# Layer 1's edge sum in a graph network: message rows gathered per block of edges into a ring, and taken by a slot number

### What is the reference?

```python
all_msg = jnp.einsum('nf,rfo->rno', h, weight)          # 16 relations
msg = all_msg[rel_type, src] * norm
gate = jax.nn.sigmoid(all_gate[rel_type, src])[:, None]
agg = jax.ops.segment_sum(msg * gate, dst, num_segments=n_nodes)
x = x + jax.nn.relu(agg)
```

### Which lines change?

`setup` makes two more tables: the number of the block that each step uses, as a slot number in a ring of 64 (block number modulo 64) and as the count of blocks that must be there (block number plus 1). The row numbers in `msg_table` are now made once per block, turned on TensorE, and written to HBM (`index_dram`); the field `IDX1` of the edges is gone, and one field fewer is gathered and turned.

`relation_edges` loads all 784 columns of row numbers at its start. GpSimd gathers once per block, 784 times, into a ring of 64 blocks; from block 64 on, each gather waits until the sums that may use its slot are done. SyncE counts each group of 8 gathers that has landed into one semaphore. TensorE reads 9 numbers per batch into registers (8 slots, one count), waits until that many blocks are there, and takes its right-hand operand at the slot in the register. VectorE no longer converts row numbers or copies the fields of a batch.

```diff
-FIELDS = 6
-LOC, SRC, IDX1, W0, W1, TAIL = range(FIELDS)
+FIELDS = 5
+LOC, SRC, W0, W1, TAIL = range(FIELDS)
+RING = 64
...
                 link(nc.vector.reduce_sum(tile_of[:, :], passed[:, :, :], AX.X))
                 link(nc.vector.tensor_tensor(blockf[:, :], step_no[:, :], tile_of[:, :], ALU.subtract))
                 nc.vector.tensor_scalar_min(block_of[:, :], blockf[:, :], float(NB - 1)).then_inc(s["steps_ready"], 1)
+                link(nc.vector.tensor_scalar_min(blockf[:, :], blockf[:, :], float(NB - 1)))
+                nc.vector.tensor_scalar_add(block1[:, :], blockf[:, :], 1.0)
+                link(nc.vector.tensor_scalar(lap[:, :], blockf[:, :], 1.0 / RING, (RING - 1) / (2.0 * RING), ALU.mult, ALU.subtract))
+                link(nc.vector.tensor_scalar_add(lap[:, :], lap[:, :], MAGIC))
+                link(nc.vector.tensor_scalar_add(lap[:, :], lap[:, :], -MAGIC))
+                nc.vector.scalar_tensor_tensor(slot[:, :], lap[:, :], -float(RING), blockf[:, :], ALU.mult, ALU.add).then_inc(s["slots_set"], 1)
                 link(nc.vector.tensor_scalar_mul(tile_base[:, :], tile_of[:, :], float(P)))
+                for k in (1, 2):
+                    dve.wait_ge(loaded[k], 32)
+                nc.vector.scalar_tensor_tensor(index_f, raw[0:NBP, 2, :], float(NP), raw[0:NBP, 1, :], ALU.mult, ALU.add).then_inc(s["index_made"], 1)
                 dve.wait_ge(s["tile_t"], 1)
-                nc.vector.tensor_copy(tile_i[:, :], pc[0:SC, 256:256 + P]).then_inc(s["tile_c"], 1)
+                nc.vector.tensor_copy(tile_i[:, :, :].rearrange("c k p -> c (k p)"), pc[0:SC, P:4 * P]).then_inc(s["tile_c"], 1)
...
@@ -347,6 +365,13 @@
                         variance(i // TC + 1)
                     if i % TC == 5 and i // TC + 1 < NT // TC:
                         scales(i // TC + 1)
+                    if i in (4, 5):
+                        half = i - 4
+                        some = slice(4 * half, min(BP, 4 * half + 4))
+                        n = some.stop - some.start
+                        dve.wait_ge(s["index_turned"], half + 1)
+                        nc.vector.tensor_copy(index_b[:, :].rearrange("e (p j) -> e j p", j=BP)[:, some, :],
+                                              ps[half][:, 0:n * NBP].rearrange("e (j p) -> e j p", j=n)).then_inc(s["index_set"], 1)
                     if i == CONVERT:
                         dve.wait_ge(s["rows_in"], SC * 16)
                         nc.vector.tensor_copy(dstf[:, :, :], got[:, :, 0, :]).then_inc(s["by_step"], 1)
...
@@ -409,13 +432,23 @@
                 pe.wait_ge(s["counts_in"], 1)
                 nc.tensor.matmul(pc[:, 0:NT - 1], t["ones"][0:NBP, :], count[0:NBP, :], start=True, stop=True).then_inc(s["counted"], 1)
                 pe.wait_ge(s["steps_ready"], 1)
-                nc.tensor.transpose(pc[0:SC, 256:256 + P], tile_of[:, :], t["ident"][:, :]).then_inc(s["tile_t"], 1)
+                pe.wait_ge(s["slots_set"], 1)
+                nc.tensor.transpose(pc[0:SC, P:2 * P], tile_of[:, :], t["ident"][:, :])
+                nc.tensor.transpose(pc[0:SC, 2 * P:3 * P], slot[:, :], t["ident"][:, :])
+                nc.tensor.transpose(pc[0:SC, 3 * P:4 * P], block1[:, :], t["ident"][:, :]).then_inc(s["tile_t"], 1)
                 pe.wait_ge(s["w_in"], 16)
                 turn(0)
                 for i in range(NT):
                     if i + 1 < NT:
                         turn(i + 1)
                     multiply(i)
+                    if i in (2, 3):
+                        pe.wait_ge(s["index_made"], 1)
+                        half = i - 2
+                        for j in range(4 * half, min(BP, 4 * half + 4)):
+                            last = nc.tensor.transpose(ps[half][:, (j - 4 * half) * NBP:(j - 4 * half + 1) * NBP], index_f[:, j * P:(j + 1) * P],
+                                                       t["ident"][0:NBP, 0:NBP])
+                        last.then_inc(s["index_turned"], 1)
                     if i in turns:
                         turn_edges(*turns[i])
                     if i in (SPLIT, SPLIT + 1):
...
@@ -1233,65 +1266,67 @@
 def relation_edges(nc, t, ins):
-    name = "e1_"
+    AHEAD = RING // G
     ctx = ExitStack()
     with ctx:
         def sb(n, shape, dt=F32):
-            return ctx.enter_context(nc.sbuf_tensor(name + n, shape, dt))
-        sem = ctx.enter_context(semaphores(nc, name))
-        U = 4
-        stage = sb("stage", [P, 2, G, FIELDS])
+            return ctx.enter_context(nc.sbuf_tensor("e1_" + n, shape, dt))
+        sem = ctx.enter_context(semaphores(nc, "e1_"))
         S = sb("S", [P, 2, G, P])
-        index = sb("index", [P, U, G], I32)
-        rows = sb("rows", [P, U, G, F])
-        p_sum = [ctx.enter_context(nc.psum_tensor(name + f"psum{i}", [P, 2, F], F32)) for i in range(4)]
-        p_col = ctx.enter_context(nc.psum_tensor(name + "pcol", [P, 512], F32))
-        gathered = [[sem(f"gathered{u}_{g}") for g in range(G)] for u in range(U)]
-        staged, pace, indexed, made, sum_done, zeroed, added = (
-            sem(n) for n in ("staged", "pace", "indexed", "made", "sum_done", "zeroed", "added"))
+        index = sb("index", [P, NB], I32)
+        rows = sb("rows", [P, RING, F])
+        p_sum = [ctx.enter_context(nc.psum_tensor(f"e1_psum{i}", [P, 2, F], F32)) for i in range(4)]
+        p_col = ctx.enter_context(nc.psum_tensor("e1_pcol", [P, 512], F32))
+        gathered = [sem(f"gathered{k}") for k in range(AHEAD)]
+        index_in, ready, pace, made, sum_done, zeroed, added = (
+            sem(n) for n in ("index_in", "ready", "pace", "made", "sum_done", "zeroed", "added"))
         with nc.Block() as block:
+            @block.sync
+            def _(sp):
+                sp.dma_start(index[:, :], t["index_dram"]).then_inc(index_in, 16)
+                for j in range(NB // G):
+                    sp.wait_ge(gathered[j % AHEAD], 16 * G * (j // AHEAD + 1))
+                    sp.sem_inc(ready, G)
             @block.gpsimd
             def _(pool):
-                def batch(it, u):
-                    b = it * U + u
-                    pool.wait_ge(indexed, b + 1)
-                    freed(pool, sum_done, (b - (U - 1)) * 4)
+                pool.wait_ge(index_in, 16)
+                for j in range(NB // G):
                     pool.sem_inc(pace, 1)
-                    for g in range(G):
-                        nc.gpsimd.indirect_dma_start(rows[:, u, g, :], None, t["msg_table"][:, :],
-                                                     bass.IndirectOffsetOnAxis(ap=index[:, u, g:g + 1], axis=0)).then_inc(gathered[u][g], 16)
-                batches(pool, batch, U)
+                    for b in range(j * G, (j + 1) * G):
+                        if b >= RING:
+                            pool.wait_ge(sum_done, (b - RING + NT - 1) // 2 + 1)
+                        nc.gpsimd.indirect_dma_start(rows[:, b % RING, :], None, t["msg_table"][:, :],
+                                                     bass.IndirectOffsetOnAxis(ap=index[:, b:b + 1], axis=0)).then_inc(gathered[j % AHEAD], 16)
             @block.vector
             def _(dve):
-                def look_up(it, u):
-                    for g in range(G):
-                        freed(dve, gathered[u][g], it * 16)
-                    nc.vector.tensor_copy(index[:, u, :], t["edges"][:, span((it * U + u) * G, G), IDX1]).then_inc(indexed, 1)
-                def one_hot(it, u):
-                    b = it * U + u
-                    nc.vector.tensor_copy(stage[:, u % 2, :, :], t["edges"][:, span(b * G, G), :]).then_inc(staged, 1)
-                    dve.wait_ge(staged, b + 1)
+                def one_hot(b):
+                    if b >= NBAT:
+                        return
                     freed(dve, sum_done, (b - 1) * 4)
                     for g in range(G):
-                        last = nc.vector.tensor_scalar(S[:, u % 2, g, :], p_col[:, 0:P], stage[:, u % 2, g, LOC:LOC + 1],
-                                                       stage[:, u % 2, g, W1:W1 + 1], ALU.is_equal, ALU.mult)
+                        last = nc.vector.tensor_scalar(S[:, b % 2, g, :], p_col[:, 0:P], t["edges"][:, b * G + g, LOC:LOC + 1],
+                                                       t["edges"][:, b * G + g, W1:W1 + 1], ALU.is_equal, ALU.mult)
                     last.then_inc(made, 1)
-                def batch(it, u):
-                    b = it * U + u
+                nc.vector.tensor_copy(p_col[:, 0:P], t["col_no"][:, :]).then_inc(zeroed, 1)
+                dve.wait_ge(zeroed, 1)
+                one_hot(0)
+                nc.vector.memset(t["agg"][:, :, :], 0.0).then_inc(zeroed, 1)
+                dve.wait_ge(zeroed, 2)
+                for b in range(NBAT):
                     tile = tiles_of(nc, dve, t, b)
-                    if exists(b + 2):
-                        look_up(it + (u + 2) // U, (u + 2) % U)
-                    if exists(b + 1):
```

(69 more changed lines are left out.)

### Where does the old version spend its time?

How to read it: one execution, slowest core, us unless ns; L and a number is a source line. 1 busy time by engine, 2 the same in 40 slices (tenths; PEclk the granted TensorE clock), 3 DMA queues, 4 the chain that set the end, 5 groups by cost and what they waited for, 6 DMA issues and landing times. The chain is left out here.

```text
span 5723.2 us, 77123 instructions
## 1 busy us (share of the span) xinstructions
PE 4340.5 (76%) x14421; PEld 2704.4 (47%) x14421; DVE 3967.4 (69%) x13233; ACT 2521.1 (44%) x7575; POOL 3345.5 (58%) x3571
## 2 busy tenths in 40 slices
PE   5677888878899997888888656666666467777774
PEld 3355666665444443333333334444444345555553
DVE  5566666666322225666666678888888789999998
ACT  3366666777222220000000245555554477766663
POOL 3677776760000005777777667777776477777772
PEclk9799999999999997656665677877788777777776
DMA  7899787876444443333333234444443355555553
GB/s 242 325 325 279 220 261 230 259 244 195 128 147 147 147 147 117 106 105 106 105 106 105 81 87 113 113 112 113 112 113 91 111 161 161 162 159 158 161 161 111
DMA packets 537854, 904.76 MB, mean 158 GB/s; under 512 B 74646, under 2 KB 397047, under 8 KB 532290
## 3 DMA queue, kind: packets, MB, share of 16 engines
q0 software_dynamic: 162608, 464.27, 27.4%
q1 hardware_dynamic: 374802, 435.88, 24.9%
HBM read 594.94 MB, written 308.81 MB: 158 GB/s over the span
## 5 line engine op out<-in xcount | busy, mean ns | idle before, releaser
L1637 POOL DMA_INDIRECT a_rows<-head_table,a_index x1664 | 1583.6, 952 | 537.2 <-issue 370.3
L1263 POOL DMA_INDIRECT e_rows<-msg_table,e_index x832 | 786.8, 946 | 1165.8 <-DVE e_index L1274 930.6
L1961 PE MATMUL a_psum<-a_rows,a_S 128*128 128x272 f32 (+1 forms) x3328 | 1214.1, 525 | 70.0 <-DVE agg L1856 68.9
L1324 PE MATMUL e_psum<-e_rows,e_S 128*128 128x256 f32 x1664 | 870.0, 640 | 184.9 <-DMA e_rows<-msg_table,e_index 121.6
L1227 POOL DMA_INDIRECT sorted<-e_sent,e_index x832 | 806.5, 969 | 333.4 <-issue 192.1
L1961 PEld LDWEIGHTS a_psum<-a_rows,a_S 128*128 128x128 f32 x3328 | 821.0, 263 | 287.4 <-DVE agg L1856 117.7
L1856 DVE TENSOR_TENSOR agg<-agg,a_psum 128x128 f32 (+2 forms) x3328 | 812.1, 284 | 79.5 <-PE a_psum L1961 61.7
L1324 PEld LDWEIGHTS e_psum<-e_rows,e_S 128*128 128x128 f32 x1664 | 388.3, 285 | 666.7 <-DMA e_rows<-msg_table,e_index 279.1
L1052 DVE TENSOR_TENSOR x<-x,e_pred 128x256 f32 x1072 | 451.1, 421 | 344.2 <-PE e_pred L1172 192.4
L742 PE MATMUL n_pm<-agg,n_hT 128*128 128x512 f32 x1568 | 686.6, 596 | 0.0
L1172 PE MATMUL e_pred<-e_back,e_S 128*128 128x256 f32 x2144 | 566.8, 403 | 63.5 <-DVE x L1052 36.7
(11 more groups left out here) (309 smaller groups left out, 5885.7 us busy)
## 6 DMA issues: line engine op xcount, KB each, us to landing
e_back<-sorted SPq DMA_DIRECT2D x268, 520.0 KB, 5.3
msg_table<-n_msg SPq DMA_DIRECT2D x49, 2048.0 KB, 7.5
a_loc_row<-loc_step SPq DMA_DIRECT2D x104, 512.0 KB
e_loc_row<-loc_half SPq DMA_DIRECT2D x104, 256.0 KB
a_rows<-head_table,a_index POOLq DMA_INDIRECT x1664
sorted<-e_back SPq DMA_DIRECT2D x24, 1040.0 KB
sorted<-zero SPq DMA_DIRECT2D x24, 1040.0 KB
sorted<-s_zeros POOLq DMA_DIRECT2D x16, 1040.0 KB
```

The source lines that it names most:

```text
L1263: nc.gpsimd.indirect_dma_start(rows[:, u, g, :], None, t["msg_table"][:, :], bass.IndirectOffsetOnAxis(ap=index[:, u, g:g + 1], axis=0)).t ...
L1324: last = nc.tensor.matmul(p_sum[g // 2][:, g % 2, :], S[:, u % 2, g, :], rows[:, u, g, :], start=True, stop=True)
L1637: nc.gpsimd.indirect_dma_start(rows[:, u, g, 0:F + H], None, t["head_table"][:, :], bass.IndirectOffsetOnAxis(ap=index[:, u, g:g + 1], axi ...
L1961: nc.tensor.matmul(p_sum[g % 4][:, 0:WL], S[:, u, g, :], rows[:, u, g, 0:WL], start=True, stop=True).then_inc(s["sum_done"], 1)
```

### What were the times without the change?

| What | Value |
|---|---|
| Time, median of 3 runs | 5738.57 us (5736.27 to 5743.45) |
| The profiled execution's own time | 5724.9 us |
| Its span in the profile | 5723.2 us |
| PE (TensorE matmul) busy, whole span | 4340.5 us (76%) |
| DVE (VectorE) busy | 3967.4 us (69%) |
| POOL (GpSimd) busy | 3345.5 us (58%) |
| Granted TensorE clock, mean | 0.808 of full speed |
| `relation_edges`, by its first gather and last add | 2188.7 to 3234 us, about 1045 us |

### What did the forecast say?

The prediction took GpSimd's gathers to bound layer 1's edge sum; -60 us for gathers, +3 for the start and +8 for the tail gave about -49 us, so 5690 us; it predicted 5692 us, range 5668 to 5745.

### Faster or slower?

New time over old: 0.9899, so faster.

The changed kernel takes 5684.9 us (median of 4 runs, 5679.84 to 5690.19), the kernel before 5739.63 us beside it (4 runs, 5736.27 to 5743.45): 55 us less. The ratio of their runs is 0.9899, with a 95% interval of 0.9881 to 0.9917 (the quotient of the two medians, 0.9905, lies in it), that is 48 to 68 us less. The forecast was 5692 us.

What follows compares the result with a forecast made beforehand.

Steps and rivals of the forecast that it cites:

- 48 gathers fewer: Layer 1's edge sum, bound by GpSimd: removing 48 gathers at 1.25 us each takes 60 us off the path.
- The start: Start of layer 1's edge sum: loading the row numbers adds an estimated 3 us to the path.
- The tail: End of layer 1's edge sum: TensorE has one or two batches of 8 steps left, adding some 8 us, perhaps 16.
- TensorE as the new bound: Layer 1's edge sum: register loads at low clock make batches 10.2 us, kernel near 5760 us; chance of slower 0.13.
- The clock: TensorE in layer 1's edge sum: granted clock, 0.59 before, rises once it stops waiting every step; gathers stay the bound.
- Setup: In setup, a few small operations are gained and others lost; taken as even.

### Why was the prediction right?

**The main cause: 48 gathers fewer on the engine that bounds the stage.** Before, GpSimd gathered the message rows once per step, 832 times, one every 1.25 us without a wait of note; after, once per block, 784 times, at the same pace. The stretch from first to last gather shrank from 1039.0 to 978.8 us. Two runs show that this is the cause and the rest of the change is not: with 48 useless gathers added to the changed kernel its ratio to the kernel before was 1.0016 (1.0006 to 1.0026), the gain gone, and with 48 gathers left out of the kernel before, and nothing else changed, the ratio was 0.9891 (0.9875 to 0.9908), the whole gain or more (the change itself: 0.9899, 0.9881 to 0.9917).

What counts seems to be the instruction's slot on GpSimd and not its bytes; no run parted the two, since each put back or left out whole gathers. The rows speak for the slot. A gather of 128 rows of 1 KB holds GpSimd for 0.946 us and 0.30 us pass before the next one, while its rows land 2.7 us after issue (median before) and the DMA engines are busy for 0.37 of the stage. In the setup of the kernel before seven gathers of 128 rows of 2.5 KB (the fields of a block, five times 128 integers) hold it for the same time and, but for the first, start 1.25 us apart. The first row is of the gathers of the stage, the others are of setup:

```profile
DMA to landing us min/median/max: 2.6/2.7/4.1
```

```profile
L454 POOL DMA_INDIRECT s_got<-edge_blk,s_block_of x7: 946/948/1141, 45.6 to 53.4; - x7
```

```profile
50.86 0.95 POOL L454 DMA_INDIRECT s_got<-edge_blk,s_block_of  x1 [0.30 <-issue]
52.11 0.95 POOL L454 DMA_INDIRECT s_got<-edge_blk,s_block_of  x1 [0.30 <-issue]
```

The Trainium skill, on its page "Perfetto Trace Analysis", section "DMA Instruction — SWDGE (GPSIMD)", says that such an instruction ends in the profile when the last of its descriptors is written, not when the data have moved. The trace agrees: the instruction ends after 0.946 us, and the rows land 2.7 us after issue.

**The start, +3 us forecast:** the first gather starts 3.96 us into the stage, 1.07 before, as it waits for the load of the row numbers: +2.9 us. The forecast named no row for its 3 us, so that it came so near is in part luck; the load landed 3.1 us after its issue.

**The tail, +8 us and perhaps 16 forecast:** too large. From the last gather's start to the end of the last add it grew from 6.3 to 11.2 us, 4.9 us. The forecast counted the one or two batches of eight steps that TensorE still has to multiply, at 1.17 us a step. Two things were wrong in that term.

The first is the step. The 1.17 us came from a merged row of two steps in 2.34 us, at a granted clock of 0.50; each of its steps began when its own rows had landed, the second after a wait of 0.65 us. A step by itself shows 1.19 us at that clock. In an unbroken stretch of the changed kernel, at the same clock, nine matmuls took 3.76 us, some 0.84 us a step of two, and the last batch, at full clock, took 3.81 us, 0.48 us a step (window and its length in us, busy us of TensorE, its weight loads, VectorE, ScalarE and GpSimd with their instructions, granted clock, DMA share, GB/s):

```profile
3176.24:3180.00 3.76, 3.76 (x9) 3.04 (x10) 0.92 (x4) 0.00 (x0) 2.85 (x4) 0.50 0.35 104
...
3187.70:3191.51 3.81, 3.80 (x16) 2.74 (x16) 3.23 (x16) 0.00 (x0) 0.00 (x0) 1.00 0.00 0
```

The second is the engine. TensorE had one batch left after the last gather had landed, as forecast, but VectorE set the end: 10.5 of the 11.2 us are its one-hots of the last batch (2.64 us), its adds of the batch before (3.69), a pause of 0.56 and its last adds (3.70), one after the other. In a run with 24 unused semaphores added TensorE's last batch took 5.37 us instead of 3.81, and the same stretch 11.4 us instead of 11.2.

**TensorE as the new bound, 10.2 us a batch forecast as the way to a slower kernel:** it fails by the same wrong step, and by its price for TensorE's nine register reads a batch, 0.74 us, taken from a pause of VectorE. Even at the low clock eight steps of 0.84 us are 6.7 us, an estimate from the row above. The trace shows two batches, 32 matmuls with the nine register reads between them, as one busy stretch of 9.34 us, so the reads were hidden there. With half of the gathers left out, the stage ran at 6.9 us a batch, bound by VectorE (busy 232 of 250 us), against 9.4 us that the gathers need. At 9.4 us a batch neither engine was close.

**The clock, expected to rise:** it did, from 0.60 to 0.75 of full speed over the stage, but the gain did not come from it. With the 48 gathers put back it stayed at 0.74 and the time was back. In the kernel before with 48 gathers less it rose to 0.70 in the old order of work.

**Setup, taken as even:** it is, as far as the profiles tell. The first scatter of the stage behind it starts at 161.8 and 158.0 us with the old setup (the kernel before, and the one with gathers left out), and at 158.9 to 160.1 us in four profiles with the new one.

The forecast sum, 60 us less for the gathers and 3 and 8 us more for start and tail, was 49 us less and so a little short of the measured 55, by the tail. What the change gave back of the 60 us is its start and its tail; the kernel before with 48 gathers missing has neither, and its stage took 987.5 us against 995.0.

### What carries over to other kernels?

When an engine issues one fixed-price instruction after another with no wait between, the stage's length is the count of those instructions times their pace, and its two ends: reading the pace (here 1.25 us) and the count from the trace gave that term of the gain to within a microsecond. The cost of another engine's step must not be read from rows in which that engine keeps pace with the bound; take it from a stretch where it runs through. The end of a stage is to be read by itself: here GpSimd bounds the middle, and VectorE's last one-hots and adds the end. After the change the stage is still bound by gathers: 9.4 us a batch of eight steps against 6.9 us when half of the gathers are left out.

### What did the runs show that was not expected?

TensorE's busy time depends on how its work is fed: the same 1664 matmuls count 870 us when each step waits for its own gather and 586 us in unbroken batches. If busy time went inversely with the clock, 870 us would become 870 x 0.60/0.75 = 696, an estimate, so the clock explains only part of it. The rest shows at equal clock: at 0.50 a step by itself is 1.19 us long, and in an unbroken stretch some 0.84. A slot number in a register as the address of the right-hand operand showed no price: the shortest matmuls take 378 ns with it and 379 ns without.

Layer 0's edge stage took from 1109 to 1131 us in six executions (1109 and 1113 with the old stride of the edge fields, 1115 to 1131 with the new one, too few to tell an effect of it from scatter), so a difference of two profiled spans is to be read stage by stage. The pause of 3.36 us between two stages in the profile before, 1.08 to 1.24 us in five others, did not come from the number of semaphores, as 24 unused ones added to the changed kernel left it at 1.24 us; its cause was not found.
